# A fused attention and expert block: a separate program for the last batch, and keys projected before queries

**Trace summary.** The page is one execution under the profiler, slowest core; times in us unless marked ns, Lnnn a source line. Parts: engine busy times, 40 slices in busy tenths (PEclk is TensorE's granted clock), DMA queues, the critical chain, the costliest instruction groups (busy, mean ns, idle before and its releaser), DMA issues.

```text
span 559.6 us, 18996 instructions
## 1 busy us (share of the span) xinstructions
PE 487.8 (87%) x6772; PEld 426.8 (76%) x6773; DVE 392.1 (70%) x1341; ACT 265.9 (48%) x816; POOL 174.6 (31%) x145
## 2 busy tenths in 40 slices
PE   2979999899999999999985840899999999999991
PEld 1858888788888888888974740788888888888881
DVE  6766668877687686876875578686666676666661
ACT  3755374362562743626545171544554445544440
POOL 3543122252341421524305142023333233322332
PEclk9999999899999999999997565899999999999997
DMA  8656566533524526244349584033323333233321
GB/s 289 204 180 198 153 183 196 173 97 96 167 84 144 180 59 192 94 112 146 86 139 390 214 335 133 20 58 59 58 48 46 56 56 55 48 47 56 56 33 23
DMA packets 38495, 69.47 MB, mean 124 GB/s; under 512 B 4656, under 2 KB 22832, under 8 KB 36912
## 3 DMA queue, kind: packets, MB, share of 16 engines
q1 hardware_dynamic: 31168, 58.95, 33.3%
q0 software_dynamic: 7152, 9.34, 9.9%
q10 hardware_dynamic: 128, 0.53, 0.4%
HBM read 38.62 MB, written 22.86 MB: 110 GB/s over the span
## 4 chain that ended last, share of the span: by engine, by line
PE 59%; issue 19%; DVE 8%; POOL 6%; DMA 4%; ACT 1%; SPq 1%; POOLq 0%; DVEq 0%; ACTq 0%
PE pj L787 19%; PE po L816 9%; PE pj L594 8%; PE pj L585 5%; PE ps L808 4%; PE pj L701 3%; PE po L641 3%; PE ps L622 2%; POOL expert_rows L1456 2%; DMA expert_rows<-toks,place 2%; PE ps L779 2%; POOL soft L1442 2%; PE pj L712 1%; DVE q_n L1056 1%; DVE soft L1067 1%
## 5 line engine op out<-in xcount | busy, mean ns | idle before, releaser
L787 PE MATMUL pj<-gu,xg_t 128*128 x468 | 127.3, 410 | 1.1 <-DVE xg_t L1380 1.1
L866 ACT ACTIVATE soft<-soft,s_min 128x64 f32<-128x64 f32 x256 | 85.1, 334 | 50.3 <-DVE s_min L1067 50.2
L1503 POOL DMA_INDIRECT out<-y,w_out x39 | 60.9, 1561 | 151.1 <-DVE y L1367 138.4
L787 PEld LDWEIGHTS pj<-gu,xg_t 128*128 128x128 f32 x468 | 83.2, 191 | 15.2 <-issue 1.5
L1442 POOL TENSOR_TENSOR soft<-soft,s_inv 128x512 f32<-128x512 f32 x32 | 33.8, 1056 | 112.3 <-DVE s_inv L1074 112.2
L991 ACT ACTIVATE hid_t<-ps 128x512 fp32r<-128x512 f32 x39 | 23.4, 599 | 94.2 <-PE ps L808 94.2
L1375 DVE TENSOR_TENSOR w_down<-w_d,w_down 128x1024 fp32r<-128x1024 f32 x39 | 47.8, 1225 | 27.8 <-ACT w_down L977 27.8
L816 PEld LDWEIGHTS po<-w_down,hid_t 128*128 128x128 f32 x468 | 61.2, 191 | 4.7 <-DVE hid_t L1385 1.6
L816 PE MATMUL po<-w_down,hid_t 128*128 128x256 f32 x468 | 62.2, 283 | 1.4 <-DVE hid_t L1385 1.4
L1067 DVE CUSTOM_DVE_ANT_0 soft<-ps,cst 128x64 f32<-128x64 f32 x256 | 39.8, 220 | 33.3 <-PE ps L622 33.1
L594 PE MATMUL pj<-xln_t,w_qkv 128*128 128x256 f32 x384 | 51.0, 290 | 4.5 <-DVEq L394 3.0
(11 more groups left out here) (144 smaller groups left out, 762.1 us busy)
## 6 DMA issues: line engine op xcount, KB each, us to landing
k_n<-k_n SPq DMA_DIRECT2D x64, 128.0 KB
values_by_token<-by_turns SPq DMA_DIRECT2D x16, 512.0 KB, 2.6
gu<-in_wgu SPq DMA_DIRECT2D x8, 1024.0 KB, 9.0
xg<-expert_rows SPq DMA_DIRECT2D x39, 129.0 KB, 2.0
w_d<-in_wd SPq DMA_DIRECT2D x8, 512.0 KB, 7.6
toks<-in_x_perm SPq DMA_DIRECT2D x8, 256.0 KB, 5.8
cx<-in_ctx_t SPq DMA_DIRECT2D x8, 256.0 KB, 4.2
toks<-in_x SPq DMA_DIRECT2D x8, 256.0 KB, 3.1
```

What stands on the lines that cost most here:

```text
L787: mm = nc.tensor.matmul(out[:, :], xg_t[:, slot, xpart, c * P:(c + 1) * P], gu[:, bass.ds(col + (wpart * WGU + at + c * F), F)], start=(k ...
L866: ins = nc.scalar.activation(soft[:, n, k, :], soft[:, n, k, :], ACT.Exp, bias=s_min[:, n, k:k + 1], scale=-1.0, accum_out=s_sum[:, n, k:k ...
L1503: pool.indirect_dma_start(out_rows, bass.IndirectOffsetOnAxis(ap=w_out[:, out, 1:2].bitcast(I32), axis=0), y[:, out % 2, :], None, compute ...
```

**Timings so far.**

| what | value |
|---|---|
| time, median of 3 runs | 565.81 us (565.3 to 566.25) |
| the profiled execution's own time | 561.46 us |
| its span | 559.6 us |
| mean granted TensorE clock | 0.945 |
| busy share: TensorE, VectorE, ScalarE, GpSimd | 87%, 70%, 48%, 31% |
| first scores of the last batch start | 286.93 us |
| last output product evicted | 324.15 us |
| last row of the tables' count (`cnt`) | 336.58 us |

**Task.**

```python
q = (query @ Wq.T + bq).reshape(b, s, 16, 64)          # query = layernorm(x); k, v from the context
scores = jnp.einsum('bshd,bsgd->bshg', q, k) / 8
out = jnp.einsum('bshg,bsgd->bshd', jax.nn.softmax(scores, axis=-1), v)
x = x + tanh(g_xattn) * (out.transpose(0, 2, 1, 3).reshape(b, -1, 1024) @ Wo.T + bo)
h = layernorm(x)
weights, selected = sparsemixer_eval(h @ router_w.T)   # top 2 of 8, masked softmax gates
for e in range(8):                                     # dense_w from weights and selected
    out = out + dense_w[:, e:e + 1] * ((silu(h @ w_gate[e].T) * (h @ w_up[e].T)) @ w_down[e].T)
x = x + tanh(g_ffn) * out
```

**Modification.**

- `last_body` on TensorE, VectorE, ScalarE and GpSimd replaces the branches for the last batch. The output product of batch 6 is cut into four parts between the scores, all routing of batch 6 comes later, and its last parts (`choices`, `gates_of`, `places`) run after the second normalization of batch 7.
- The last two batches each have rows and places of their own, behind all other buffers, and banks other than the work banks.
- The residual input of batch 7 goes into `xp` and is loaded ahead of the expert weights.
- Keys are projected before queries in every batch but the first; TensorE no longer waits for the release of the four query banks ahead of the scores.
- VectorE's order in the loop's body changes, and splits of expert weights move.

```diff
-        STEADY = ("v0", "q0", "q1", "q2", "q3", "k0", "k1", "k2", "k3", "v1", "v2", "v3")
+        STEADY = ("v0", "k0", "k1", "k2", "k3", "q0", "q1", "q2", "q3", "v1", "v2", "v3")
...
+        def is_late(b):
+            return isinstance(b, int) and b >= B - 2
+
         def rows_of(b):
-            return last_rows if is_last(b) else rows
+            return late_rows[b - B + 2] if is_late(b) else rows
...
             def body(b, left):                                    # sync
                 last = left == 0
                 if last:
+                    sp.wait_ge(xln_done, B)
+                    sp.dma_start(xp[:, :, :], tiled(batch_of(x, b))).then_inc(xr_in, 16)
                     sp.wait_ge(pj_done, 12 * B)
                     expert(0)
...
             def scores(b, n):                                     # tensor
                 if n == 0:
-                    for i in range(4):
-                        used_up(pe, b - 1, f"q{i}")
                     pe.wait_ge(k_moved, 128 * b + 128)
...
+            def last_body(b):                                     # tensor
+                scores(b, 0)
+                project_out(b - 1, 0, 0)
+                scores(b, 1)
+                project_out(b - 1, 0, 1)
+                scores(b, 2)
+                project_out(b - 1, 1, 0)
+                scores(b, 3)
+                project_out(b - 1, 1, 1)
+                weigh(b, 0)
+                weigh(b, 1)
+                project_last(0)
+                weigh(b, 2)
+                route_a(b - 1)
+                project_last(1)
+                weigh(b, 3)
+                project_last(2)
+                route_b(b - 1)
+                project_last(3)
...
             batches(act, body)                                    # scalar; last body: exps alone
-            for e in (0, 1, 4):
-                expert_hi(e)
+            route_a(B - 2)
+            second_rows(B - 2)
+            expert_hi(0)
+            expert_hi(1)
+            route_b(B - 2)
+            expert_hi(4)
             route_a(B - 1)
...
             def normed_2(b):                                      # vector
                 dve.wait_ge(rs2_done, b + 1)
-                if not is_last(b):
+                if not is_late(b):
                     at_least(dve, scattered, 64 * b)
...
             def body(b, left):                                    # vector
...
                 inverse(b, 0)
+                if before_last:
+                    expert_lo(3, 0)
+                if not first:
+                    residual(b - 1, 1)
+                turned(b, 0)
                 masked(b, 2)
                 ahead("v0")
-                turned(b, 0)
-                if not first:
-                    residual(b - 1, 1)
                 inverse(b, 1)
                 masked(b, 3)
...
+            def last_body(b):                                     # vector
+                masked(b, 0)
+                gates_of(b - 2)
+                masked(b, 1)
+                inverse(b, 0)
+                places(b - 2)
+                masked(b, 2)
+                inverse(b, 1)
+                residual(b - 1, 0)
+                masked(b, 3)
+                turned(b, 0)
+                inverse(b, 2)
+                turned(b, 1)
+                residual(b - 1, 1)
+                result(b, 0)
+                inverse(b, 3)
+                norm_2(b - 1)
+                result(b, 1)
+                turned(b, 2)
+                normed_2(b - 1)
+                turned(b, 3)
+                result(b, 2)
+                result(b, 3)
+                largest(b - 1)
...
             batches(dve, body)
-            gates_of(B - 2)
             residual(B - 1, 0)
             residual(B - 1, 1)
             norm_2(B - 1)
+            choices(B - 2)
+            normed_2(B - 1)
+            gates_of(B - 2)
             places(B - 2)
-            normed_2(B - 1)
-            for half in range(2):
-                expert_lo(0, half)
             largest(B - 1)
...
                 if left == 0:                                     # gpsimd
+                    normal(b, 0)
+                    scatter(b - 2, (0,))
+                    normal(b, 1)
+                    scatter(b - 2, (1,), (0,))
+                    normal(b, 2)
+                    scatter(b - 2, (1,), (1,))
+                    rows_biased(b)
+                    normal(b, 3)
+                    residual(b - 1)
+                    return
```

More of the change, by code:

```diff
@@ L482, in body @@
                 at_least(sp, x1_done, b)
-                sp.dma_start(xr[:, :, :], tiled(batch_of(x, b))).then_inc(xr_in, 16)
+                if not last:
+                    sp.dma_start(xr[:, :, :], tiled(batch_of(x, b))).then_inc(xr_in, 16)
                 if not (isinstance(b, int) and b == 0):
@@ L684, in route_c @@
                 pe.wait_ge(member_done, b + 1)
-                if isinstance(b, int) and b >= B - 2:
+                if is_late(b):
                     pe.wait_ge(sm_done, STEPS * B)
@@ L717, in body @@
             def body(b, left):
-                last = left == 0
+                if left == 0:
+                    last_body(b)
+                    return
                 first = isinstance(b, int) and b == 0
                 def ahead(*units):
-                    if not last:
-                        project(b + 1, units)
+                    project(b + 1, units)
                 scores(b, 0)
@@ L729, in body @@
                     project_out(b - 1, 0)
-                if not last:
-                    turn_tokens(b + 1)
+                turn_tokens(b + 1)
                 scores(b, 1)
@@ L737, in body @@
                 scores(b, 3)
-                ahead("q0", "q1")
+                ahead("k0", "k1")
                 weigh(b, 0)
-                ahead("q2", "q3")
+                ahead("k2", "k3")
                 if not first:
@@ L743, in body @@
                 weigh(b, 1)
-                ahead("k0", "k1")
+                ahead("q0", "q1")
                 if not first:
@@ L747, in body @@
                 weigh(b, 2)
-                if last:
-                    project_last(0)
-                ahead("k2", "k3")
+                ahead("q2", "q3")
                 weigh(b, 3)
-                if last:
-                    project_last(1)
                 ahead("v1", "v2", "v3")
-                if not first and not last:
+                if not first:
                     route_c(b - 1)
+            def last_body(b):
[17 more added lines that the diff above has]
+                project_last(3)
             pe.wait_ge(cst_in, 16)
@@ L896, in context_hi, with expert_hi @@
                 nc.scalar.activation(cx_t[:, HI, :, :], cx[:, :, :], ACT.Copy).then_inc(cx_hi, 1)
-            def expert_hi(e):
+            def expert_hi(e, halves=(0, 1)):
                 act.wait_ge(gu_in[e], 16)
-                for half in range(2):
+                for half in halves:
                     nc.scalar.activation(gu_half(e, HI, half), gu_half(e, LO, half).bitcast(F32), ACT.Copy)\
@@ L910, in body @@
             def body(b, left):
-                last = left == 0
+                if left == 0:
+                    for n in range(STEPS):
+                        exps(b, n)
+                    return
                 first = isinstance(b, int) and b == 0
-                if not last:
-                    context_hi(b + 1)
+                before_last = isinstance(b, int) and b == B - 2
+                context_hi(b + 1)
                 exps(b, 0)
-                if not last:
-                    tokens_out(b + 1)
+                tokens_out(b + 1)
+                if before_last:
+                    expert_hi(3, (0,))
                 exps(b, 1)
+                if before_last:
+                    expert_hi(3, (1,))
                 exps(b, 2)
-                if not last:
-                    copy_out(b + 1, "q0")
+                copy_out(b + 1, "k0")
                 exps(b, 3)
-                if not last:
-                    copy_out(b + 1, "q2")
+                copy_out(b + 1, "k2")
                 if not first:
                     route_a(b - 1)
-                if not last:
-                    copy_out(b + 1, "k0")
+                copy_out(b + 1, "q0")
                 if not first:
                     second_rows(b - 1)
-                if not last:
-                    copy_out(b + 1, "k2")
-                    copy_out(b + 1, "k3")
+                copy_out(b + 1, "q2")
+                copy_out(b + 1, "q3")
                 if not first:
@@ L1200, in places @@
                                               ALU.add))
-                if not isinstance(b, int) or b < B - 2:
+                if not is_late(b):
                     release_now(dve, b + 1, "rank")
@@ L1206, in places @@
                 chain(nc.vector.tensor_reduce(place_f[:, :, :], hot[:, :, :, :], AX_X, ALU.add))
```

(55 more changed lines are left out.)

60 lines of the change are left out of this document (31 added, 29 removed).

**After the run.** The changed kernel takes 548.59 us (median of 4 runs, 546.25 to 550.45) where the kernel before takes 565.55 us (4 runs, 564.07 to 566.25). The profiled execution took 549.04 us with a span of 547.2 us, 12.4 us less than that of the kernel before, whose profiled execution was quicker than all its timed runs. The traces therefore explain 12.4 us; the medians are 17.0 us apart.

A forecast was written before the change was run, and what follows sets the result against it. It took batches to be bound by TensorE until the last, and the last by waits. Gains of 12 us there, 2 in the loop and 1 in the tail sum to 15: 551 us, 8 times in 10 between 545 and 559.

The forecast's parts named there:

- The wait for the scatter of batch 5 stretches the last batch: Last batch: batch 6's rows wait for a 6.15 us transfer that releases VectorE at 306 us; own rows remove this.
- The last output product ends near 312 us, 12 us sooner: Last batch: exponentials, 10.7 us from 289.5, end at 300; about 7 us of later work and some 5 of packing follow.
- The output product ran at the low clock: End of the last batch: with the clock at half speed, the output product's 36 matmuls were said to run slowly, 4.91 us.
- In the loop 0.3 us a batch, 2 us: Loop: dropped waits and earlier keys shrink the gaps ahead of the scores, 8.7 us in all, by 2 us.
- The tail gives 1 us: After the last output product: same length less 1 us, as placing batch 6 moves behind the second normalization.
- The way to the other side: Slower case: VectorE's new order holds up TensorE 3 us in each of seven batches, last batch keeps waits; 575 us, slower 0.04.
- the sum of 15 us: Whole kernel: 12 us from the last batch, 2 us from the loop and 1 us from the tail.

**Why the prediction was right, and where it was not.**

The forecast was 551 us, between 545 and 559; the time is 548.59 us. Direction, range and the size of the whole were right; one mechanism and several terms were not, and that the sum came so near is in part luck, as its misses cancel.

**The main cause of the outcome.** TensorE is the engine that both stages wait for: it was busy 34.9 of the 36.8 us of a body of the loop, and 189 of 195 us among the experts. The change took away time in which it stood still in program order behind something it did not need yet. There are two such places; the intervals don't tell which is worth more.

In the batches up to the last, new orders and fewer waits closed gaps of 0.3 to 0.7 us, some three a batch, and in two bodies of the loop the idle time of TensorE fell from 1.9 and 1.4 us to 0.2 each. With this part alone the kernel took 554.99 us beside 561.75 (ratio 0.9869, 0.9818 to 0.9919), and the stretch from the first scores of batch 0 to those of batch 7 fell from 254.0 to 247.9 us. How much of it is the keys' place and how much VectorE's order was not measured.

In the last batch TensorE no longer stands at the transposes of batch 6 with the products of batch 7 behind them. With the new program of the last batch alone the kernel took 558.17 us beside 561.75 (ratio 0.9923, 0.9889 to 0.9957). With only the routing of batch 6 put back early in the otherwise changed kernel, TensorE idled 5.49 us there, and the kernel took 555.22 us beside 561.9 (0.9869, 0.984 to 0.9897, against 0.9723 for the whole change). From the first scores of batch 7 to the count of each expert's rows TensorE was idle 17.7 us before and 11.7 after, and 15.8 with the routing early: so 4.1 of the 6.0 us are the routing's place, as far as one trace each can tell.

Point by point:

- *The wait for the scatter of batch 5 stretches the last batch, and rows of its own let the rest run ahead.* This step failed. Rows of its own for batch 6, alone in the old kernel, gave 561.38 us beside 561.75 (ratio 0.9977, 0.9946 to 1.0008), and the idle time at the transposes went from 4.58 to 4.22 us. The chain of waits had shown the 6.15 us of the transfer as the last to end, but residual, statistics, inverse root and normalization of batch 6 held the transposes to 19.3 us after the first scores, where the scatter had held them to 20.0. The normalization could begin 1.4 us sooner, but took 1.48 us instead of 0.73 while GpSimd scaled beside it. A wait that ends last is worth no more than its lead over the next one. With the new order the buffer may count: the wait put back into the changed kernel left 2.20 us of idle time, though by the ratios (0.9766 against 0.9723) the times are not told apart.
- *The last output product ends near 312 us, 12 us sooner, from a sum of ScalarE's exponentials, 7 us behind them and 5 us of packing.* Its second half was evicted at 310.3 us, 13.8 sooner, but 4.9 us of that were there when the batch began. The batch itself, from first scores to that eviction, went from 37.2 to 28.3 us: 9.0 us where 12 were reckoned. The exponentials took 12.1 us, 1.0 of it idle, where 10.7 were reckoned (14.6 before, 3.5 of it idle), and what came behind them 13.5 us where 12 were reckoned (18.8 before). So the larger gain, 5.2 us, lies behind the exponentials, and 2.6 us in them.
- *The output product ran at the low clock, 36 matmuls in 4.91 us.* Misread: that is 0.136 us a matmul, as in the changed kernel, where 12 took 1.63 us. Only the 12 ahead of them were slow, 2.93 us.
- *In the loop 0.3 us a batch, 2 us.* Mis-sized: 5.3 us in the trace of the changed kernel. A body of the loop took 36.8 us with TensorE busy 34.9, not 34 us with 32; 34 us is the length of a stretch of the trace that is not cut at batches. The reckoning looked at the gaps ahead of the scores alone, 8.7 us in all, of which 5.3 lie in batches 0 and 7; 5.1 us remain in these two after the change. It missed two gaps elsewhere: 0.44 to 0.56 us ahead of the first projection unit in five batches, where the unit waited for the bank of the second residual, and 2.5 us in seven pieces ahead of products of the values. Of the gaps ahead of the scores, 2.4 us stood at the four waits for the query banks; put back into the changed kernel these waits left 2.8 us of gaps, and the kernel took 553.77 us beside 561.9 (ratio 0.9839, 0.9809 to 0.9869).
- *The tail gives 1 us.* It took some: from the eviction to the count of rows it kept its length (11.8 us before, 11.6 after), and it has 0.6 us more from there to the experts' first tile and 0.9 us more in the experts. Why is open.
- *The way to the other side: a transpose ahead of the third masking holds up TensorE by 3 us in each of seven batches, and the last keeps its waits: 575 us.* Seven times 3 us on 565.8 would be 587 us. There is such an idle ahead of the last scores, which was not there before, in two batches: 1.27 us in batch 0 and 0.50 us in batch 6. Batch 0 to batch 1 takes 34.8 us instead of 32.2; 0.8 us of that is a stop inside a row of like matmuls, longer than before. In the other batches up to the last no such idle is listed.

So the sum of 15 us rests on a last batch reckoned 3 us too high, a loop reckoned 3 us too low and a tail of the wrong sign. The two traces are 12.4 us apart and the medians 17.0, on either side of the forecast; the kernel before had 561.75 and 561.9 us in later rounds instead of 565.55.

The clock is a part of the 9.1 us by which the last batch, from first scores to the count of rows, got shorter. Its granted mean there rose from 0.70 to 0.86 of full speed, and the same matmuls kept TensorE busy 28.2 us instead of 31.3. So 3.1 us are put down to the clock and 6.0 us to less idle time. The 3.1 us are not firm: in four traces with the new program of the last batch the same matmuls took 28.2, 30.1, 30.9 and 32.5 us. Before, the clock stood at the lower of its two levels, 1.2 GHz, from about 300 to 320 us; in the stretch of 5 us before it fell TensorE was busy 3.65 us, in the one in which it fell 2.83 us, and in the one in which it came back 5.00 us. The granted clock is the third number from the end:

```profile
292.00:297.00 5.00, 3.65 (x69) 3.35 (x58) 2.50 (x25) 3.87 (x25) 2.03 (x2) 1.00 0.94 286
297.00:302.00 5.00, 2.83 (x174) 2.38 (x160) 3.24 (x28) 2.59 (x16) 3.74 (x5) 0.76 1.00 401
...
317.00:322.00 5.00, 5.00 (x89) 4.66 (x89) 2.58 (x11) 0.78 (x2) 0.00 (x0) 0.70 0.39 92
```

The Trainium skill, in TensorE: Matmul & The Clock Gate, Part 1: The HAM clock gate, says that "the default state is throttled, and activity releases the throttle"; the trace agrees, as the clock came back in a stretch in which TensorE was busy throughout. With the whole change the dip ahead of the output product was short (a mean of 0.66 from 297 to 302 us); with the last batch's part alone it came 5 us later in the batch and slowed the output product. No edit was aimed at that moment. It may be one reason why this part alone, at 558.17 us, gave only 4.3 us by its ratio, but that was not tested.

**What to carry to other kernels.**

An engine that runs its program in order pays for where it stands in it: look for work that is ready behind a wait, and move the waiting piece back, before making the awaited thing faster. Here that was worth 4.1 us of idle time, by the traces. Before removing the wait that the chain shows, look for the chain that ends just under it; here the second was 0.7 us shorter, and taking the first away alone gained nothing that could be measured. Four waits that, by the program, are over by the time they are read were not free in the body of a hardware loop (0.5 to 0.9 us each time around), and a late release of a shared bank (here by the second residual) cost 0.4 to 0.6 us a batch. Before you read a length as the work of an edit, compare it between traces that share that part of the program: here such lengths differed by over 3 us ahead of the last batch, and the idle time of the engine was the steadier measure.

**What the runs showed of the hardware that was not expected.**

Waits that, by the order of the program, had long been met cost TensorE time only in the hardware loop. With the waits for the query banks put back into the changed kernel, the four of them, each followed by an increment of a semaphore, left gaps of 0.47, 0.85, 0.74 and 0.77 us ahead of the first scores of the loop's four bodies and none in the unrolled bodies with the same waits. The profile names VectorE's last copy of the values as what ended these gaps. It ended 0.1 to 0.5 us ahead of the scores and releases one of the same banks, but a later turn than the waits ask for; in an unrolled body the scores began before it had ended (248.81 us, the copy at 249.10). In the loop the waits' values are worked out in registers; whether that, the increments or the loop's branch beside them makes up the time was not separated.

TensorE stops inside rows of like matmuls with no wait between them. In the kernel with the query waits put back:

```profile
294.16 0.62 PE L634 MATMUL ps<-k_n,q_n 64*32 64x64 f32 x22 [0.64 <-DVE s_min L1101]
296.95 0.89 PE L634 MATMUL ps<-k_n,q_n 64*32 64x64 f32 x42 [2.17 <-issue]
```

A row of 64 scores is cut after 22, for 2.17 us, and the profile shows nothing that ended it. Six of the eight kernels have one or two such stops in the last batch, not all at the same place in their code: 1.92 us before, 0.66 after, 1.25 with the last batch's part alone, 1.18 with the routing early. They begin while the DMA engines are busy with expert weights, at a share near 1.0; a seventh has one of 0.46 us at a share of 0.24. Batch 0, too, has one in every kernel, of 0.96 to 2.38 us, at a share of 1.07 to 1.12. The queue of kind "instruction" moves 3 packets and 0.05 MB between 297 and 318 us of the kernel before. Ahead of each of the six stops of over 1 us in the last batch, one of its packets of 0.02 MB starts in the 1.1 to 1.8 us before, and none starts in the stop. The Trainium skill, in Runtime: NRT & Kernel Launch, section Instruction fetch mechanics, says that each engine refills its instructions in blocks of 16 KiB over a DMA queue of its own, and that this is mostly hidden. The packets agree with the size. That the stops are such a refill, held up behind other transfers, is argued from their place and was not tested.

Some of VectorE's instructions took longer beside a scaling on GpSimd. Adding a constant to the variances (128x2) took VectorE 0.17 us in most batches, but 1.03 us in the changed kernel's last batch, where it ran beside a scaling on GpSimd (298.38 to 299.43 us) and ended with it. In the chain of waits:

```profile
298.43 1.03 DVE ve L1058
```

With the routing early it took 1.41 us, from 299.55 to 300.96, beside a scaling from 299.88 to 300.92. The same kind of instruction was slowed in the normalization with own rows alone; VectorE's maskings beside a scaling kept their 0.22 us. No edit tested it.
